# Who clears the first value blocks, and when VectorE fills the pads, at the start of a gated cross-attention kernel

## The diff under test

GpSimd clears `vd_small` behind the identity, ahead of its first power, where VectorE did so first of all. VectorE begins with the pads of `w_first_c`, `cT_first` and `w_c`; the pad of `ctxT` is filled between the first group's statistics and the normed context, the pad of `cT_last` and the zeros between the normed context and the rest of the first group's norm. The ones are still set by VectorE between its first and second key spread, as the order string has it, but the clear and the ones now count on two semaphores, `cleared` and `ones_set`. TensorE's readers of padded tiles wait for four pads, not five.

```diff
@@ -93,7 +93,7 @@
 """
 
 VECTOR_ORDER = """
-cleared padded context normA0.0*2 context normA0.0*2 padded normA0.1 spread cleared normA0.1 spread A0.0*2 normA0.1
+padded context normA0.0*2 padded context padded normA0.0*2 normA0.1 spread cleared normA0.1 spread A0.0*2 normA0.1
 A0.0*3 rows A0.0 normA0.1 A0.0*2 normF0.0*3 keysA3 normF0.0 frontF0.0*2 keysA3 frontF0.0*5 gateF0.0 frontF0.0
 gateF0.0*2 frontF0.0 gateF0.0*2 A0.1 gateF0.0 A0.1 gateF0.0*5 A0.1 gateF0.0 A0.1 gateF0.0*3 A0.1 gateF0.0*2 A0.1
 gateF0.0*3 A0.1 gateF0.0 A0.1 gateF0.0*2 normF0.1*3 gateF0.0*2 normF0.1 gateF0.0*4 frontF0.1*3 gateF0.0 frontF0.1
@@ -115,7 +115,7 @@
 """
 
 POOL_ORDER = """
-constants*3 normA0.0 diagonal spreadA0.0.0 spreadA0.0.1 normA0.1 spreadA0.1.0 spreadA0.1.1 resets normA0.0 normF0.0
+constants*4 normA0.0 diagonal spreadA0.0.0 spreadA0.0.1 normA0.1 spreadA0.1.0 spreadA0.1.1 resets normA0.0 normF0.0
 keysA3 spreadA1.0.0 spreadA1.0.1 normA0.1 scaleF0.0*9 normF0.1 scaleF0.0*7 normA1.0 scaleF0.1*5 normA1.0 spreadA1.1.0
 scaleF0.1*8 normF1.0 scaleF0.1*3 spreadA1.1.1 normA1.1 scaleF1.0 normA1.1 scaleF1.0*13 normF1.1 scaleF1.0*2 normA2.0
 scaleF1.1*4 normA2.0 scaleF1.1*9 normF2.0 scaleF1.1*3 scaleF2.0*2 normA2.1 prepare scaleF2.0*5 prepare normA2.1
@@ -345,7 +345,7 @@
     K.gates_ready = once("gates_ready")
     K.rows_scaled = once("rows_scaled")
     K.fill = once("fill")
-    K.cleared = once("cleared")
+    K.cleared, K.ones_set = once("cleared"), once("ones_set")
     K.diag_steps = once("diag_steps")
     K.first_kbd = once("first_kbd")
     K.w3T_psum, K.w3T_ready = once("w3T_psum"), once("w3T_ready")
@@ -813,7 +813,7 @@
         pe.wait_ge(K.cT_ready, 1)
     else:
         yield
-        pe.wait_ge(K.padded, 5)
+        pe.wait_ge(K.padded, 4)
         pe.wait_ge(K.ctxT_loaded, 16)
         pe.wait_ge(K.w_c_loaded, 16)
     mm(K.bank[k_bank], W["k"], K.cT[p][:, :], start=True, stop=True).then_inc(K.k_psum, 1)
@@ -847,7 +847,7 @@
                    bias=K.col["k_b" if p == A0 else "bk"]).then_inc(K.k_ready, 1)
     yield
     act.wait_ge(K.v_psum, i + 1)
-    act.wait_ge(K.cleared, 2)
+    act.wait_ge(K.ones_set, 1)
     for h in range(2):
         last = act.activation(K.vd[p][half(h), :, :, :, h * (DH + 1):h * (DH + 1) + DH],
                               K.bank[v_bank][half(h), :].rearrange("p (t y j d) -> p t y j d", t=TILES, y=2, j=HP),
@@ -2506,6 +2506,8 @@
     pool.affine_select(out=K.ident[:, :], in_=K.ident[:, :], compare_op=ALU.not_equal, fill=1.0, base=0,
                        pattern=[[-1, P]], channel_multiplier=1).then_inc(K.const_steps, 1)
     yield
+    pool.memset(K.vd_small[:, :, :], 0.0).then_inc(K.cleared, 1)
+    yield
     pool.wait_ge(K.ctx_steps, 2 * TILES + 1)
     power(nc, pool, K, K.crstd[:, 1, :], K.crstd[:, 0, :], K.ctx_factors)
     yield
@@ -2563,24 +2565,23 @@
 def padded_vector(nc, dve, K):
 
     yield
-    for tile in (K.w_first_c, K.cT[A0]):
+    for tile in (K.w_first_c, K.cT[A0], K.w_c):
         dve.memset(tile[DC:P, :], 0.0).then_inc(K.padded, 1)
     yield
-    for tile in (K.cT[A1], K.cT[A3], K.w_c):
-        dve.memset(tile[DC:P, :], 0.0).then_inc(K.padded, 1)
+    dve.memset(K.cT[A1][DC:P, :], 0.0).then_inc(K.padded, 1)
+    yield
+    dve.memset(K.cT[A3][DC:P, :], 0.0).then_inc(K.padded, 1)
     dve.memset(K.zeros[:, :], 0.0).then_inc(K.padded, 1)
 
 
 def values_cleared_vector(nc, dve, K):
 
-    yield
-    dve.memset(K.vd_small[:, :, :], 0.0).then_inc(K.cleared, 1)
     yield
     dve.wait_ge(K.cleared, 1)
     for h in range(2):
         for p in (A0, A1):
             last = dve.memset(K.vd[p][half(h), :, :, :, h * (DH + 1) + DH].rearrange("p t y j -> p (t y) j"), 1.0)
-    last.then_inc(K.cleared, 1)
+    last.then_inc(K.ones_set, 1)
 
 
 def rows_scaled_vector(nc, dve, K):
```

## The computation

```python
# layer 0 attention (A0): both sides are normed, 16 heads of 8
xn  = layernorm(x, ln_g, ln_b);  xfn = layernorm(ctx, tln_g, tln_b)
q, k, v = xn @ q_w + q_b, xfn @ k_w + k_b, xfn @ v_w + v_b
w = softmax(q k^T / sqrt(dh));   y = w v
x = x + tanh(g_xattn[0]) * y
# layer 1 attention (A1): 16 heads, context as it is; layers 2 and 3: 8 and 2 heads
# after each attention: x = x + tanh(g_ffn[l]) * experts(layernorm(x))
```

## Where the time went without the edit

| | |
|---|---|
| time before, median of 3 (lowest, highest) | 260.64 us (260.57, 261.09) |
| span of the profiled execution, slowest core | 259.1 us |
| spans of the 8 cores | 256.9 to 259.1 us |
| PE busy | 241.4 us (93%) |
| DVE busy | 194.0 us (75%) |
| ACT, POOL busy | 106.9 us, 106.3 us (41% each) |
| granted TensorE clock, core by core | 0.982 (core 7, the slowest) to 0.997 |

### Its profile

One profiled execution on the slowest core, in us unless ns is written; L12 is line 12 of the kernel. 1 busy time (PEld: TensorE's weight loads), 2 busy tenths in 40 slices (PEclk: granted clock), 3 DMA queues, 4 the chain that ended last, 5 costly groups with the idle time before them and its releaser, 6 DMA issues.

```text
span 259.1 us, 5579 instructions; the slowest of 8 cores (256.9 to 259.1 us)
## 1 busy us (share of the span) xinstructions
PE 241.4 (93%) x2000; PEld 195.2 (75%) x2000; DVE 194.0 (75%) x684; ACT 106.9 (41%) x246; POOL 106.3 (41%) x163
## 2 busy tenths in 40 slices
PE   7889999999999999999999999999999998798891
PEld 7536766899759998688988888888975786476571
DVE  7793689978889568985797987756668679655865
ACT  2366753613136323454213543244515651476050
POOL 2536304784208845076421664570026614601511
PEclk9999999999999999999999999999999999689997
DMA  6996002998049000159105000000000000000001
GB/s 143 260 347 204 4 0 49 228 296 311 0 119 210 5 0 1 39 151 376 38 2 138 27 3 0 4 0 3 3 0 1 1 3 0 1 3 0 1 13 30
DMA packets 6667, 19.51 MB, mean 75 GB/s; under 512 B 1664, under 2 KB 2608, under 8 KB 6256
## 3 DMA queue, kind: packets, MB, share of 16 engines
q1 hardware_dynamic: 6640, 19.16, 25.4%
HBM read 18.81 MB, written 0.34 MB: 74 GB/s over the span
## 4 chain that ended last, share of the span: by engine, by line
PE 78%; DVE 11%; ACT 5%; issue 4%; POOL 1%; POOLq 0%; DVEq 0%
PE ps L1701 14%; PE ps L1727 14%; PE ps L1702 12%; PE ps L929 3%; PE ps L912 3%; PE ps L752 3%; PE ps L920 3%; PE ps L1142 1%; PE ps L2100 1%; PE ps L2196 1%; PE ps L2218 1%; PE ps L1391 1%; PE ps L2110 1%; PE ps L1389 1%; PE ps L1113 1%
## 5 line engine op out<-in xcount | busy, mean ns | idle before, releaser
L1810 POOL TENSOR_TENSOR work<-work 128x256 f32<-128x256 f32 x64 | 45.5, 732 | 50.5 <-DMA work<-c_scratch 25.7
L1774 ACT ACTIVATE work<-ps 128x256 f32<-128x256 f32 x88 | 33.1, 383 | 60.6 <-PE ps L1702 60.5
L1823 DVE SCALAR_TENSOR_TENSOR work<-work,ps 128x256 f32<-128x256 f32 x88 | 36.5, 415 | 18.0 <-ACT work L1774 17.7
L1727 PE MATMUL ps<-raw,work 128*128 128x128 f32 x352 | 47.6, 276 | 0.0
L1727 PEld LDWEIGHTS ps<-raw,work 128*128 128x128 f32 x352 | 44.9, 192 | 2.0 <-POOL work L1810 0.3
L1701 PE MATMUL ps<-yT_expert,raw 128*128 128x256 f32 x144 | 45.0, 394 | 0.8 <-ACT vd L1343 0.6
L1702 PE MATMUL ps<-yT_expert,raw 128*128 128x256 f32 x144 | 42.8, 379 | 0.0
L1830 DVE SCALAR_TENSOR_TENSOR work<-work,ps 128x256 f32<-128x256 f32 x88 | 36.6, 416 | 1.8
L1702 PEld LDWEIGHTS ps<-yT_expert,raw 128*128 128x128 f32 x144 | 27.4, 190 | 3.7
L1701 PEld LDWEIGHTS ps<-yT_expert,raw 128*128 128x128 f32 x144 | 22.9, 190 | 7.8 <-DVE work L1830 4.5
L684 POOL TENSOR_TENSOR raw<-raw,minus_half 128x2 f32<-128x2 f32 (+3 forms) x11 | 8.8, 802 | 31.6 <-DVE raw L716 20.3
(11 more groups left out here) (287 smaller groups left out, 445.5 us busy)
## 6 DMA issues: line engine op xcount, KB each, us to landing
work<-c_scratch SPq DMA_DIRECT2D x24, 256.0 KB, 6.4
raw<-in_experts SPq DMA_DIRECT2D x3, 1152.0 KB, 14.9
raw<-in_experts SPq DMA_DIRECT2D x4, 768.0 KB, 10.1
raw<-in_experts SPq DMA_DIRECT2D x2, 960.0 KB, 11.5
w_x<-in_w_x SPq DMA_DIRECT2D x1, 896.0 KB, 17.7
w_c<-in_w_c SPq DMA_DIRECT2D x1, 576.0 KB, 6.7
raw<-in_experts_up SPq DMA_DIRECT2D x1, 512.0 KB, 8.3
raw<-in_experts_down SPq DMA_DIRECT2D x1, 512.0 KB, 10.4
```

What stands on the lines that cost most here:

```text
L1727: last = nc.tensor.matmul(d_bank[:, i * P:(i + 1) * P], prod[:, i * P:(i + 1) * P], weight(K, p, j, 2), start=False, stop=j == J - 1 and i ...
L1774: act.activation(V.th[n % 3], K.bank[up_bank(p, g, j)][:, 0:GC], ACT.Tanh, scale=0.5).then_inc(K.th_ready.sem, 1)
L1810: pool.tensor_tensor(prod, prod, V.c[:, r, :], ALU.mult).then_inc(K.hid_made.sem, 1)
L1823: dve.scalar_tensor_tensor(out=V.gate[n % 2], in0=V.th[n % 3], scalar=1.0, in1=bank[:, 0:GC], op0=ALU.add, op1=ALU.mult).then_inc(K.gate_m ...
```

## Measured

Change in run time: -0.29%.

| | before | changed |
|---|---|---|
| time, median of 20 runs each | 261.29 us | 260.55 us |
| ratio, with its 95% interval | | 0.9971 [0.9962, 0.9980] |
| span of the slowest core in the profiled execution | 259.1 us (core 7) | 258.7 us (core 0) |
| spans of the 8 cores | 256.9 to 259.1 us | 255.8 to 258.7 us |
| DVE, POOL busy | 194.0, 106.3 us | 191.6, 109.3 us |

The changed kernel is 0.76 us faster (0.29% of 261.29). 0.84 us had been forecast (260.64 to 259.8). The kernel before itself measured 0.65 us more in its 20 runs than in the three it was shown with, so the ratio counts, not the two absolute medians. One of the 20 runs of the changed kernel took 298.57 us, with the cores of one die at a mean clock of 0.81 to 0.84, and is left out of the ratio.

The account below looks back on a forecast made before the run. In the first 15 us no engine is full and a chain through all sets the pace. 0.75 + 0.15 = 0.9 us earlier scores, 0.8 us of 260.6 kept: 259.8 us expected, between 259.2 and 260.7.

Parts of the forecast that it names:

- Behind the head: Before the first scores: TensorE stands 0.75 us for VectorE's first key spread, late behind the 1.34 us w_c pad; this goes.
- At the head: Turn of the context: starts only 0.15 us earlier than 7.88, since TensorE's 14 warm-up products run until 7.73 us.
- The pads of the head: VectorE's start: with the 1.98 us clear gone and the 1.34 us w_c pad there instead, pads end near 3.45 us.
- The context lands at 3.7 us: Context load at the head: lands at 0.81 + 2.9 = 3.7 us, so its statistics start at 3.75 instead of 4.29.
- Pads placed in waits: VectorE's head: two pads set into waits cost nothing large; normed context ready near 7.35 us instead of 7.82.
- GpSimd's clear: GpSimd's start: clearing 2,304 columns takes about 2.3 us, ending near 4.0, before its power is wanted near 5.1.
- Nearly all of it stays: From the scores on: TensorE to 35 us, then experts, fill the chain; of 0.9 us gained, 0.8 us should stay.

## Review

### Why the prediction was right, and where it was not

**The main cause.** The change is worth 0.76 us (0.29%), where 0.84 had been forecast, because it shortens one chain twice. That chain runs from VectorE's first memset over the normed context, the keys and the key spread to TensorE's first scores, and TensorE is then nearly full to the end. In a second profile of the changed kernel the scores began 1.19 us earlier in the mean of the eight cores (13.06 against 14.25 us); in a third it was 1.21, and in the first 1.06 without core 4, whose clock fell. The 1.19 us are the sum of two stretches:

| | before | changed | clear moved alone | pad moved alone |
|---|---|---|---|---|
| normed context starts, mean of 8 cores | 6.78 | 6.41 | 6.09 | 6.86 |
| from there to the first scores | 7.47 | 6.65 | 7.29 | 6.65 |
| first scores | 14.25 | 13.06 | 13.38 | 13.50 |

Giving the 1.98 us clear to GpSimd starts the normed context 0.69 us earlier (6.78 to 6.09). Taking the 1.34 us pad of `w_c` from ahead of VectorE's key spread shortens the rest by 0.82 (7.47 to 6.65), because the spread then no longer runs into GpSimd's second one. Putting pads into the head gives back 0.32 (6.09 to 6.41). 0.69 + 0.82 - 0.32 = 1.19 us. (The columns are single profiles in which the loads landed at different times; 0.15 of the 0.32 us is a later start of the context's statistics.) With the clear alone moved the kernel took 260.11 us, with the pad alone 260.66, with both 260.13 and 260.40 beside before's 261.14 and 261.09.

**Behind the head: 0.75 us from TensorE's wait for VectorE's spread, which the pad makes late.** Right in place and size, 0.82 measured; the reason was half of it. The wait of 0.75 us is gone, and TensorE's own key product of the third phase (12.49 + 1.02 us) sets the scores, as forecast. With the pad alone moved, all eight cores started their scores at 13.50 or 13.51 instead of 14.25. But the prediction took 1.45 us for the spread's own price and kept it; once moved, the spread took 0.69. Before, it began 0.14 us behind GpSimd's second spread (12.65 against 12.51 us) and lost 0.76 us to it, as much as TensorE waited. With the clear alone moved and the pad in its old place, three cores whose VectorE began 0.12 to 0.28 us ahead of GpSimd's second spread had no wait at all, and the five others had 0.75 us. So lateness brought the wait only through the collision: from 0.14 us behind GpSimd to 0.12 ahead of it, 0.26 us, was enough on one of those cores, where the pad takes 1.34. That the size came out in spite of this is owed to TensorE's key product, which ends behind a spread of either length.

**At the head: no more than 0.15 us, because fourteen warm-up products run until 7.73 us.** This step failed in size, and in its reason on most cores. The turn of the context came 0.21, 0.38 and 0.39 us earlier in the mean of the eight cores, in three profiles. The end of those products had been read on one core and taken for a fixed time; by the timelines of before it lies between 6.41 us (core 2) and 7.73 (core 7). With ten of them instead of fourteen the turn came no sooner in the mean (7.54 us against 7.51). On single cores they do hold it: by 0.32 and 0.11 us on two cores of the first profile of the changed kernel, and by 0.27 to 0.47 us on three with the clear alone moved, where the normed context is ready sooner. What holds the head on most cores is the landing of two loads. VectorE's statistics started at 3.37 to 4.43 us, on five cores behind a wait for the context, and on core 0 a wait for X (until 5.35 us) took the rest. So the head gave 0.37 us in the mean of one profile and 0.26 in another (6.78 to 6.52), but nothing at all on core 0, which was the slowest of the profiled execution, and core 6, whose context landed last, turned it 0.34 us later than before. The pads of the head had been put to end near 3.45 us. The rows of before give 4.25 - 1.98 + 1.34 = 3.61, and they ended at 3.34, because VectorE's first memset began at 0.92 us and not at 1.35, for a reason that no run here shows.

**The context lands at 3.7 us.** One core's 2.9 us from issue to landing had been taken for all. The eight cores of the changed kernel show 2.5 to 3.6 us. Before, the clear and two pads ended at 4.25 us and hid the whole of it (2.6 to 3.1 us on the eight cores); without the clear it reaches the scores.

**Pads placed in waits cost nothing large.** From the context's statistics to the normed context it took 2.49 us before and 2.50 on core 4 with the clear alone moved, where VectorE waits 0.48 us for GpSimd's power. With the pad of `ctxT` in that wait it takes 2.70. 0.2 us is small, but half of what the head gained.

**GpSimd's clear, about 2.3 us and in time.** Right: 2.02 us, done at 3.56, while its power is wanted at 5.08.

**Nearly all of it stays.** Mostly right. Against 1.19 us at the scores, the spans of the cores fell by 0.9 to 1.0 us and the time by 0.6 to 1.1 us by the three ratios. So 0.2 to 0.3 us are lost behind the scores, at a place that no run here shows, and the head gave more than forecast: that the total came so close to the forecast is partly luck. What blurs the time is the granted clock late in the kernel: in the profile of before it was 0.86 or 0.93 between 205 and 230 us on three cores and 1.00 on five; in that of the changed kernel it was lower on five. Over all runs the cores whose mean clock stays under 0.993 take some 1.7 us longer (258.75 against 257.07 before, 258.13 against 256.29 changed), with either kernel. The slowest core of a run is nearly always one of those, so the late fall hides a gain of this size in a single execution, and is not caused by the change as far as these runs show.

### What to carry to other kernels

Work that stands ahead of a load's landing is free up to the landing and not beyond, and the landing has a spread over the cores: look at all cores before naming the floor of a chain, since each core pays for its own. When a change shortens one chain in two places, run each half alone; here they brought some 0.65 and 0.6 us in the cores' spans and the whole 0.95, because a pad moved out of one critical place went into another, and because the first half alone already freed three of the eight cores from the wait of the second. When an instruction takes twice as long as another of its shape, look at what the neighbouring engine began just ahead of it: here 0.26 us decided over a wait of 0.75 us. Products that only keep TensorE busy are part of the timing: judge them by the granted clock behind them, not by whether they end in time.

### What the runs showed of the hardware

- **Idle ahead of a short burst, and the clock.** With ten products of the identity instead of fourteen TensorE stood 1.16 to 2.11 us before the context's turn, and afterwards the granted clock was 0.55 from 9.5 to 16 us on core 4, that is mostly the lower level of 1.2 GHz, before it was 1.00 again. It cost 2 to 3 us at the scores. With fourteen the stretch from 9.5 to 20 us had 1.00 on all cores but one, which was at 0.60 from 9.5 to 13.8 us in one of three profiles of the changed kernel. The idle time alone does not tell it: before the change core 2 stood 1.48 us and kept 1.00, and the one core that fell with fourteen had stood 0.64 us. Fewer products and a longer stand come together here, and no run separates them. The Trainium skill, "TensorE: Matmul & The Clock Gate", "Part 1: The HAM clock gate", says that throttled is the default and recent activity releases it. The trace agrees in the fall behind the idle stretch and in the 1.00 behind 6.5 us of busy TensorE; at the kernel's start the records show 1.00 from the first product on.
- **The same fourteen products end at different times.** Before, by their ends in the timelines, they took 4.76 us on core 2 and 6.08 us on core 7. Between 4.6 and 5.6 us core 2 had 11 records of products and core 7 had 6, with a granted clock of 1.00 in the records of both. Why is open.
- **GpSimd and VectorE spread keys at each other's cost.** Undisturbed, one spread takes VectorE 0.66 us and GpSimd 1.04. Before, VectorE's began 0.14 us behind GpSimd's second one: GpSimd's kept its 1.04 us, VectorE's took 1.45 and ended 0.55 us behind it. In the changed kernel VectorE began 0.11 us ahead of GpSimd: its two spreads took 0.69 and 0.68 us, and GpSimd's two 1.49 each. With the pad alone moved it was the same. With the clear alone moved, on three cores, VectorE's began in the last 0.16 to 0.32 us of GpSimd's first spread and took 0.71 to 0.87 us, and GpSimd's second, which began behind it, took 1.49. On this evidence the spread that is under way keeps its pace and the one that begins during it pays. The Trainium skill, "GPSIMD Engine Reference", "Key points", states that the two share their SBUF interfaces and contend when a VectorE instruction has two SBUF inputs, which these spreads have; the trace agrees. GpSimd's memset of the value blocks beside VectorE's memset showed no such loss (2.02 and 1.34 us).
